# Attention with a routed mixture of experts: weights split ahead in attention, and each routed tile finished and scattered by itself

## What was changed

- A set of buffers (pre_raw, pre_hi, pre_lo) is placed in space that attention leaves free. GpSimd loads the 24 matrices of the eight routed experts during attention, splits each in quarters of 512 columns, and stores both parts to DRAM (parts_d). SyncE later loads an expert's ready parts, 6 MB in two transfers, when its slot is free; nothing is split in the routed stage.
- A row of the sorted buffer gets a 257th column that holds the token's number (4096 in padding rows). These numbers are read back with one transfer of single elements (ids).
- The sum of x1 and the shared expert's output goes from SBUF to DRAM (context_d). For each routed tile GpSimd gathers its 128 tokens' rows from there, VectorE adds the tile's result and takes the statistics, GpSimd makes the reciprocal deviation, VectorE scales, and GpSimd scatters the rows to the output. The second sorted buffer and the last loop over blocks are gone.
- Three moves: the normalise, transpose and router steps of block 1 go from attention's last turn to the shared tiles, with block 2's steps drawn closer; the routing generator advances in three places of a shared tile instead of two; the load of the staged rows is issued from ScalarE's queue behind the copy that frees the buffer, instead of from SyncE's behind the store of the tile before.
- The zero filling of the sorted buffer stands behind the stack loads of head 1, and the stack loads of head 1 are out of the loop.

Cut to its core:

```diff
-           KC + 8: [(0, "normalise"), (0, X1_T[0])], KC + 9: [(0, X1_T[1]), (0, ROUTER)],
-           KC + 10: [(1, CTX_T[0])], KC + 11: [(1, CTX_T[1])], KC + 12: [(1, PROJECT[0])], KC + 13: [(1, PROJECT[1])],
-           KC + 15: [(1, "normalise"), (1, X1_T[0]), (1, X1_T[1]), (1, ROUTER)]}
-A_PLACES = {(0, 0): CTX_T[0], (0, 2): CTX_T[1], (1, 0): PROJECT[0], (1, 2): PROJECT[1],
-            (2, 0): "normalise", (2, 1): X1_T[0], (2, 2): X1_T[1], (3, 0): ROUTER}
+           KC + 8: [(0, "normalise"), (0, X1_T[0])], KC + 9: [(0, X1_T[1])], KC + 10: [(0, ROUTER)],
+           KC + 11: [(1, CTX_T[0])], KC + 12: [(1, CTX_T[1])], KC + 13: [(1, PROJECT[0])], KC + 14: [(1, PROJECT[1])]}
+NEXT_A = {(0, 0): CTX_T[0], (0, 2): CTX_T[1], (1, 0): PROJECT[0], (1, 2): PROJECT[1],
+          (2, 0): "normalise", (2, 1): X1_T[0], (2, 2): X1_T[1], (3, 0): ROUTER}
+A_PLACES = {}
+for a_block in range(EARLY_A, NBLK):
+    for (tile_j, tile_at), a_k in NEXT_A.items():
+        A_PLACES[(a_block - EARLY_A) * JB + tile_j, tile_at] = (a_block, a_k)
+A_PLACES.update({(0, 0): (1, "normalise"), (0, 1): (1, X1_T[0]), (0, 2): (1, X1_T[1]), (1, 0): (1, ROUTER),
+                 (1, 1): (2, CTX_T[0]), (1, 2): (2, CTX_T[1]), (2, 0): (2, PROJECT[0]), (2, 1): (2, PROJECT[1]),
+                 (2, 2): (2, "normalise"), (3, 0): (2, X1_T[0]), (3, 1): (2, X1_T[1]), (3, 2): (2, ROUTER)})
+LAST_A = max(A_PLACES)
...
-    sorted_x_d = scratch("sorted_x_d", ((ROUTED_TILES + 1) * P, EMBD), FP32)
-    sorted_y_d = scratch("sorted_y_d", (ROUTED_TILES * P, EMBD), FP32)
+    sorted_x_d = scratch("sorted_x_d", ((ROUTED_TILES + 2) * P, XR), FP32)
+    context_d = scratch("context_d", (BATCH, SEQ, EMBD), FP32)
+    parts_d = scratch("parts_d", (EXPERTS, P, 2, 3 * WCOLS), FP32)
...
+            def load_parts(e):
+                slot = (e + 1) % SLOTS
+                for part in range(2):
+                    sp.dma_start(w_parts[:, slot, part, :, :].rearrange("p m n -> p (m n)").bitcast(FP32), parts_d[e, :, part, :]).then_inc(parts_loaded, 16)
+            def parts_there(e):
+                sp.wait_ge(parts_loaded, 32 * (e + 1))
+                sp.sem_inc(w_split, 1)
+            sp.wait_ge(pre_stored, EXPERTS * 3 * 2 * 16)
             for a in range(NBLK):
                 if a:
                     sp.wait_ge(a_out, a * A_STEPS - A_STEPS + PROJECT[1] + 1)
@@ -607,40 +633,37 @@
                     sp.wait_ge(av_done, HEADS * BATCH * KC + CREDIT_AV)
                 for g in range(QB):
                     sp.dma_start(x_res_of(a)[g * VCOLS:(g + 1) * VCOLS, :, :], by_group(x_in, a, g)).then_inc(x_res_loaded, 16)
-            def load_stage(t, src):
+                if a == EARLY_A:
+                    load_parts(0)
+                if a == EARLY_A + 1:
+                    sp.wait_ge(w_split, 1)
+                    parts_there(0)
+            def store_context(a):
+                sp.wait_ge(y_evac, a * JB + JB + 1)
+                for g in range(QB):
+                    sp.dma_start(by_group(context_d, a, g), context[g * VCOLS:(g + 1) * VCOLS, a * JB:(a + 1) * JB, :]).then_inc(context_stored, 16)
...
-            def store_y(t):
-                sp.wait_ge(y_evac, TILES + t + 2)
-                sp.dma_start(sorted_y_d[bass.ds(t * P, P), :], y_sb[:, :]).then_inc(y_stored, 16)
-            sp.wait_ge(zero_filled, 2 * 16)
+                sp.dma_start(x_stage[:, :], sorted_x_d[t * P:(t + 1) * P, 0:EMBD]).then_inc(stage_loaded, 16)
+            for a in range(NBLK - 1):
+                store_context(a)
+            sp.wait_ge(zero_filled, 16)
             sp.wait_ge(scattered, TILES * 16)
+            load_stage(0)
+            load_stage(1)
+            store_context(NBLK - 1)
+            sp.dma_start(ids[:, 1:1 + ROUTED_TILES].bitcast(FP32), sorted_x_d[0:ROUTED_TILES * P, EMBD:EMBD + 1].rearrange("(t p) c -> p (t c)", p=P),
+                         allow_slow_non_contiguous=True).then_inc(ids_loaded, 16)
             sp.wait_ge(route_ready, 1)
-            load_stage(0, sorted_x_d[0:P, :])
-            load_stage(1, sorted_x_d[P:2 * P, :])
-            def turn(t):
-                load_stage(t + 1, sorted_x_d[bass.ds((t + 1) * P, P), :])
-                store_y(t - 1)
-            last = last_tile(sp)
-            with sp.Fori(1, SURE_TILES) as t:
-                turn(t)
-            with sp.Fori(SURE_TILES, ROUTED_TILES) as t:
-                with sp.If(last + 1 > t):
-                    turn(t)
-            store_y(last)
...
+            for e in range(1, EXPERTS):
+                if e >= SLOTS:
+                    tiles_done = sp.value_load(expert_end[0:1, e - SLOTS:e - SLOTS + 1], min_val=TILES + 1, max_val=TILES + ROUTED_TILES)
+                    sp.wait_ge(f2_done, tiles_done)
+                load_parts(e)
+                parts_there(e)
...
+            for e in range(EXPERTS):
+                for m, src in enumerate(expert(e)):
+                    n = 3 * e + m
+                    pool.dma_start(pre_raw[:, :].rearrange("p (c n) -> p c n", c=CB if m < 2 else IC),
+                                   src.rearrange("(c p) n -> p c n", p=P)).then_inc(pre_loaded, 16)
+                    if n:
+                        pool.wait_ge(pre_stored, n * 2 * 16)
+                    pool.wait_ge(pre_loaded, n * 16 + 16)
+                    for q in range(WCOLS // BLK):
+                        cols = slice(q * BLK, (q + 1) * BLK)
+                        step(nc.gpsimd.tensor_tensor(pre_hi[:, cols], pre_raw[:, cols], one_col[:, :].to_broadcast([P, BLK]), ALU.mult))
+                        step(nc.gpsimd.tensor_tensor(pre_lo[:, cols], pre_raw[:, cols], pre_hi[:, cols], ALU.subtract))
+                    for part, pre in enumerate((pre_hi, pre_lo)):
+                        pool.dma_start(parts_d[e, :, part, m * WCOLS:(m + 1) * WCOLS], pre[:, :].bitcast(FP32)).then_inc(pre_stored, 16)
...
-                    fetch(1, expert(0), 1)
-                if EARLY_A <= a < EARLY_A + 3:
-                    split(1, 1, a - EARLY_A)
-            pool.wait_ge(zero_filled, 2 * 16)
+                    for b in range(BATCH):
+                        for g in range(QB):
+                            step(nc.gpsimd.iota(x1[g * VCOLS:(g + 1) * VCOLS, x1_of(b * KC):x1_of(b * KC) + KC, EMBD].bitcast(INT32),
+                                                pattern=[[VCOLS, KC]], base=b * SEQ + g * BLK, channel_multiplier=1))
+            pool.wait_ge(zero_filled, 16)
             pool.wait_ge(pos_ready, 1)
             for t in range(TILES):
                 pool.indirect_dma_start(out=sorted_x_d[:, :], out_offset=bass.IndirectOffsetOnAxis(ap=token_pos[:, t:t + 1], axis=0),
                                         in_=x1[:, x1_of(t), :], in_offset=None).then_inc(scattered, 16)
-            for e in range(1, EXPERTS):
-                if e == 1:
-                    pool.wait_ge(route_ready, 1)
-                    pool.wait_ge(y_evac, TILES + 1)
-                    pool.wait_ge(scattered, TILES * 16)
-                elif e >= SLOTS:
-                    tiles_done = pool.value_load(expert_end[0:1, e - SLOTS:e - SLOTS + 1], min_val=TILES + 1, max_val=TILES + ROUTED_TILES)
-                    pool.wait_ge(w_split, e)
-                    pool.wait_ge(f2_done, tiles_done)
-                slot = (e + 1) % SLOTS
-                fetch(e + 1, expert(e), slot)
-                for m in range(3):
-                    split(e + 1, slot, m)
-            all_stored = pool.value_load(expert_end[0:1, EXPERTS:EXPERTS + 1], min_val=(SURE_TILES + 1) * 16, max_val=(ROUTED_TILES + 1) * 16)
-            pool.wait_ge(w_split, EXPERTS + 1)
-            pool.wait_ge(y_stored, all_stored)
-            def gather(a):
-                if a >= Y_BUFS:
-                    pool.wait_ge(out_stored[a % Y_BUFS], a // Y_BUFS * (QB * 16))
-                for j in range(JB):
-                    t = a * JB + j
-                    pool.indirect_dma_start(out=y_rows[a % Y_BUFS][:, j, :], out_offset=None, in_=sorted_y_d[:, :],
-                                            in_offset=bass.IndirectOffsetOnAxis(ap=token_pos[:, t:t + 1], axis=0)).then_inc(gathered[a % Y_BUFS], 16)
-            for a in range(2):
-                gather(a)
-            for a in range(NBLK):
-                if a + 2 < NBLK:
-                    gather(a + 2)
-                rstd_of(ln_d, a + 1, a % 2)
+            rows_d = context_d.rearrange("b s c -> (b s) c")
+            out_rows = out.rearrange("b s c -> (b s) c")
+            def pair_of(t):
+                pair = ids[:, t:t + 2] if isinstance(t, int) else ids[:, bass.ds(t, 2)]
+                nc.gpsimd.tensor_copy(id_pair[:, :], pair).then_inc(ids_ready, 1)
+            def gather(t):
+                pool.wait_ge(ids_ready, t + 1)
+                pool.sem_inc(gather_begun, 1)
+                pool.indirect_dma_start(out=c_rows[:, :], out_offset=None, in_=rows_d,
```

(151 more changed lines are left out.)

37 lines of the change are left out of this document (11 added, 26 removed).

## The program it belongs to

```python
x = layernorm(x + attention(x))              # 4096 tokens x 256, fp32
shared = geglu(x, w1s, w2s, w3s)             # (gelu(x @ w1) * (x @ w2)) @ w3, 256 -> 1024 -> 256
idx = argmax(x @ Wg, axis=-1)                # 8 experts
final = sum over e of where(idx == e, geglu(x, W1[e], W2[e], W3[e]), 0)
out = layernorm(x + shared + final)
```

## The kernel as it stood

| what | value |
|---|---|
| time, median of 3 runs | 1896.69 us (1892.49 to 1897.83) |
| the profiled execution's own time | 1898.24 us |
| its span | 1895.7 us |
| PE busy | 1745.8 us, 92% |
| ScalarE busy | 1161.8 us, 61% |
| VectorE busy | 661.7 us, 35% |
| GpSimd busy | 403.4 us, 21% |
| DMA queue q0 (GpSimd's) | 11248 packets, 39.16 MB, 6.4% of 16 engines' span |
| DMA queue q1 | 124160 packets, 102.21 MB, 27.1% of 16 engines' span |
| split of one matrix on GpSimd (L714, L715; 27 each) | 3613 ns and 4589 ns |
| load of one 1 MB matrix (w_raw) | 7.5 us from issue to landing |

### One profiled run, no edit

How to read it: one execution, slowest core, us unless ns; L and a number is a source line. 1 busy time by engine, 2 the same in 40 slices (tenths; PEclk the granted TensorE clock), 3 DMA queues, 4 the chain that set the end, 5 groups by cost and what they waited for, 6 DMA issues and landing times.

```text
span 1895.7 us, 33337 instructions
## 1 busy us (share of the span) xinstructions
PE 1745.8 (92%) x10895; PEld 970.2 (51%) x10896; DVE 661.7 (35%) x1504; ACT 1161.8 (61%) x1434; POOL 403.4 (21%) x245
## 2 busy tenths in 40 slices
PE   7977999999999999999999989999997999999950
PEld 6822222222222222222222478888886887888840
DVE  6832222222222222222222344444452333333335
ACT  2367999999999999999999522222221222222210
POOL 5325000000000000000000023200024887365026
PEclk9988999999999999999999889999998999999985
DMA  7998432433424334243342020000002434031015
GB/s 188 327 209 242 60 63 36 66 47 51 65 34 66 54 45 66 34 64 59 40 66 45 12 89 12 12 12 12 1 34 70 150 103 150 24 115 67 28 50 144
DMA packets 137778, 142.62 MB, mean 75 GB/s; under 512 B 77792, under 2 KB 112224, under 8 KB 133728
## 3 DMA queue, kind: packets, MB, share of 16 engines
q1 hardware_dynamic: 124160, 102.21, 27.1%
q0 software_dynamic: 11248, 39.16, 6.4%
q10 hardware_dynamic: 2320, 0.57, 0.2%
HBM read 99.50 MB, written 42.40 MB: 75 GB/s over the span
## 4 chain that ended last, share of the span: by engine, by line
PE 81%; POOL 5%; SPq 4%; DMA 3%; issue 2%; DVE 2%; ACT 2%; POOLq 0%; ACTq 0%; DVEq 0%
PE psum L1431 25%; PE psum L1415 21%; PE psum L1506 17%; PE psum L1517 9%; PE psum L1526 3%; POOL y_rows L794 2%; SPq L595 2%; ACT probs L867 2%; POOL sorted_x_d L768 2%; PE psum L1465 2%; PE psum L1340 2%; DMA x_stage<-sorted_x_d 1%; PE psum L1460 1%; PE psum L1470 1%; POOL w_parts L715 1%
## 5 line engine op out<-in xcount | busy, mean ns | idle before, releaser
L867 ACT ACTIVATE probs<-psum 128x1024 f32<-128x1024 f32 x1024 | 942.7, 1134 | 50.4 <-DVE psum L1088 42.8
L1431 PE MATMUL psum<-probs,v_stack 128*32 128x512 f32 x4096 | 550.3, 610 | 0.0
L1415 PE MATMUL psum<-q_stack,k_stack 64*128 64x512 f32 x2048 | 460.2, 496 | 28.4 <-DMA v_stack<-v_d 11.6
L1415 PEld LDWEIGHTS psum<-q_stack,k_stack 64*128 64x128 f32 x2048 | 189.6, 185 | 565.0 <-ACT probs L867 540.2
L1088 DVE TENSOR_TENSOR psum<-psum,band 128x256 f32<-128x256 f32 (+3 forms) x608 | 217.2, 359 | 701.0 <-PE psum L1415 695.1
L1506 PE MATMUL psum<-w_parts,xt_hi 128*128 (+1 forms) x1088 | 349.3, 402 | 8.4 <-issue 3.9
L893 ACT ACTIVATE hidden<-psum 128x512 f32<-128x512 f32 x136 | 81.2, 597 | 335.9 <-PE psum L1506 335.9
L1506 PEld LDWEIGHTS psum<-w_parts,xt_hi 128*128 128x128 f32 x1088 | 201.5, 189 | 59.4 <-issue 16.4
L1506 PE MATMUL psum<-w_parts,xt_lo 128*128 (+1 forms) x544 | 215.2, 396 | 0.0
L1517 PE MATMUL psum<-w_parts,ht_hi 128*128 (+1 forms) x1088 | 204.4, 289 | 4.4 <-issue 2.6
L1174 DVE TENSOR_TENSOR hidden<-hidden,psum 128x512 f32<-128x512 f32 x136 | 93.5, 688 | 289.0 <-ACT hidden L893 289.0
(11 more groups left out here) (180 smaller groups left out, 983.0 us busy)
## 6 DMA issues: line engine op xcount, KB each, us to landing
w_raw<-in_L_ffn_W POOLq DMA_DIRECT2D x24, 1024.0 KB, 7.5
k_stack<-k_d SPq DMA_DIRECT2D x64, 256.0 KB
q_stack<-q_d SPq DMA_DIRECT2D x64, 128.0 KB
k_stack<-k_d SPq DMA_DIRECT2D x64, 128.0 KB
k_stack<-far_d SPq DMA_DIRECT2D x64, 112.0 KB
sorted_x_d<-zeros SPq DMA_DIRECT2D x1, 5120.0 KB, 38.9
x_stage<-sorted_x_d SPq DMA_DIRECT2D x37, 128.0 KB, 2.1
sorted_y_d<-y_sb SPq DMA_DIRECT2D x36, 128.0 KB, 1.7
```

What stands on the lines that cost most here:

```text
L867: nc.scalar.activation(probs[:, at:at + 2, :], score_buf[BUF[n]], ACT.Exp).then_inc(exp_done, 1)
L1415: last = mm(buf[:, slot, :], k_stack[par][group, kc * P:(kc + 1) * P], q_stack[par][group, at:at + BLK], start=True, stop=True)
L1431: last = mm(p_acc[b][VCOLS * qb:VCOLS * (qb + 1), :], v_stack[b][:, kc, :], probs[:, c % RING * QB + 2 * half + slot, :], start=kc == 0, s ...
```

## Measured

Faster: a run takes 3.8% less time than it did.

The changed kernel takes 1823.6 us (median of 4 runs, 1816.94 to 1825.64) against 1895.26 us before (4 runs, 1892.49 to 1897.83). The ratio is 0.9616, with a 95% interval of 0.9591 to 0.9641. The profiled execution took 1824.14 us and has a span of 1822.3 us.

The account below looks back on a forecast made before the run. Attention was taken as bound by ScalarE and PE, routed tiles by PE, with PE idle in the last stretch. 1896.7 - 58 (finish) - 7 (routed stage) + 8 (late stacks) = 1839.7; predicted 1840 us, 1815 to 1862.

Parts of the forecast that it names:

- the main cause: Stretch after the last down projection: PE has nothing to do for 67.7 us; claimed to be the largest term.
- the main term: Stretch after the last down projection: 35 of 36 routed tiles finished beside PE, gain 58 us.
- its two smaller terms: Routed stage: net gain 7 us; attention: 8 us lost on late stack loads.
- the remaining finish: After the last routed tile: its add, statistics, scale and scatter, estimated at 10 us.
- The sign of the term: Attention: 75 MB of weight traffic was to cost time, 8 us on late stacks.
- a net gain of 7 us: Routed stage: earlier routing and staging loads from ScalarE's queue, less the slow read of token numbers, gain 7 us.
- half of PE's waits won back: Routed stage: about half of PE's idle 11.6 us (1440 to 1500) and 9.8 us (next 300 us) regained.
- The read of 4992 single numbers: Sync queue: some 21 us at 66 ns a packet, delaying the first gather and expert 1's loads.
- the late staged rows: Routed stage: largely behind PE's 9.8 us idle; loads issued from ScalarE's queue should help win back about half.
- The other side: Attention: each of 30 stack loads 2.5 us late gives back 75 us, time 1907 us; slower given 0.05.
- The rival: Attention: extra traffic makes 30 stack loads 2.5 us late each, 75 us lost, 1907 us; slower given 0.05.

## Afterwards

### Why the prediction was right on the whole, and where its steps missed

The forecast was 1840 us, within 1815 to 1862; the kernel took 1823.6 us. It named the main cause, but the main term was somewhat too large, and its two smaller terms missed.

**The main cause.** Before, behind the last down projection stood 67.7 us in which PE had nothing: 32 indirect gathers on GpSimd, one about each 1.25 us, with additions, statistics and stores. The change gives each routed tile its own gather, sum and scatter beside PE's work on the next, and leaves one tile's finish: 15.6 us. With this finish alone put back as it was, the changed kernel took 1880.16 us instead of 1823.6 us, and the last stretch 72 us. So this part makes 52 (by the two traces) to 59 (by the ratios) of the 72 us.

**The size of that term.** The forecast put the remaining finish at 10 us and the gain at 58 us. It took 15.6 us, and the gain was 52 us. Some 4.2 us pass between the end of the last matmul and the last scatter, 2.3 us go until it has landed, and the other 9 us lie behind the landing. The trace has a DRAIN of GpSimd there, 8.73 us long, behind which the program ends; it is as long in all six kernels that end with this scatter. The forecast had no term for it. In the kernel before it took 5.51 us and ran beside the last stores. What makes it that long, and whether GpSimd could be done earlier, wasn't tried.

**Attention.** The forecast charged 8 us for stack loads (a head's queries, keys and values) made late by 75 MB of weights' traffic. The charge is nothing. Two exponentials twelve heads apart, at the passages to heads 3 and 15, in the kernel before, and then in the changed kernel, which moves that traffic from 182 to 865 us:

```profile
300.24 1.11 ACT probs L867
...
1006.49 1.11 ACT probs L867
```

```profile
289.62 1.10 ACT probs L934
...
995.85 1.11 ACT probs L934
```

Twelve heads take 706.2 us in both, 58.85 us each. A DMA share of 0.64 and 223 us of splits on GpSimd stayed hidden behind ScalarE and PE. The sign of the term was wrong too, because a step was missing: in the kernel before, the fill of the sorted buffer with zeros (5 MB) was issued ahead of head 1's loads, the issue behind it stood 33.7 us in the sync queue, and PE waited 11.6 us for the loads. The change moves the fill behind these loads, and the forecast did not price that line. With the fill put back in front the kernel took 1839.22 us, 16 us more by the ratios.

**The passage to the shared tiles.** The trace gained another 17.4 us between the passage to head 15 and the first shared tile and gave 4.6 us back in the shared tiles; the forecast had no term for either. With the projection, normalising and router steps of the first blocks at their old places the kernel took 1825.20 us, which the medians don't tell from 1823.6 us; by the ratios it is 4.9 us more, with intervals that overlap. From the passage to head 15 to the last shared tile that kernel took 424.3 us, the one before 430.2 us, and the six that have the moves 417.2 to 420.7 us. So of the 12.8 us in the pair of traces some 3.6 to 7 us belong to these moves. The cause of the other 6 us is open; the execution before went 10 us at a granted clock of 0.50 there, which is the 1.2 GHz level, where the one after had 1.00 and the one with the old places nothing lower than 0.74.

**The routed stage.** The forecast saw a net gain of 7 us there: half of PE's waits won back, less a slow read of the token numbers. What came is +13.3 and -15.3 us. The gain is the routing generator's: with it advanced at two places of a tile instead of three the kernel took 1832.10 us, 9 us more by the ratios. The read of 4992 single numbers, put at 21 us from the mean time of a packet, landed in 4.7 us. The mean of 66 ns is one over packets of 4 bytes to 8 KB; in the trace a packet of 4 bytes took 9 ns, by which the read comes to an estimated 2.8 us on 16 engines, before its landing.

**The late rows.** The loss is a step that the forecast had the wrong way round. It took the late staged rows (the 128 KB transfer that brings a routed tile's rows) for a matter of where they are issued, and had no term for what the new 6 MB loads of an expert's ready weights do to them. Beside such a load a staged row's transfer took 10.4 to 12.4 us in six places, where the four longest had taken 5.4 to 6.2 us before. That is longer than the 9.9 us of a tile, so PE waited in these six places, 10.5 us in all, and the matmuls behind such a wait ran slower:

```profile
1572.05 5.88 PE psum L1576 x24
...
1578.32 10.87 DMA x_stage<-sorted_x_d
...
1590.31 4.53 PE psum L1587 x24
```

A down projection takes 2.83 us at a granted clock of 1.00 and 4.53 us here, where the granted clock from 1590 to 1595 us was 0.66. Beside the loads of experts 3 to 7 such a tile lost 2.8 to 4.2 us, beside that of expert 1 it lost 6.2 us. With the loads of experts 3 to 7 cut to 64 of 6144 columns (their tiles then multiply by what the slot held) the kernel took 1804.13 us. With all bytes moved, but in pieces of 2 KB instead of 24 KB, it took 1797.18 us, PE never waited for a staged row, and a load landed in 16.9 us instead of 15.0. The stretch from first to last routed tile was 356.9 us before, 372.2 us after the change and 346.2 us with the short pieces. So the length of the pieces is the cause and not the bytes. The Trainium skill's page "DMA: Bandwidth & Descriptors", section "Queues, rings and completion order", says that each DMA engine goes round-robin between the queue rows that have work and drains a whole packet of one before it turns to the next. These runs agree in direction, and for the long pieces nearly in size. A piece of 24 KB took 0.91 us on its engine (median in the trace), so a staged row's eight pieces of 1 KB to an engine, each behind one such piece, would be an estimated 7.3 us late: with the 2.1 us that the row takes alone some 9.4 us, where 10.4 to 12.4 us were measured. A piece of 2 KB took 0.09 us, which by the same working gives under 3 us, but up to 7.0 us were measured. What the rest is stays open.

**The other side.** The rival, that each stack load comes late and attention gives back 75 us, did not happen, as the twelve heads show.

**The sum.** Term by term the two traces against the forecast: the finish gained 52 us (forecast 58), attention up to head 15 gained 10.6 us (forecast a loss of 8), the passage and the shared tiles gained 12.8 us (no term), and the routed stage with its start lost 2.0 us (forecast a gain of 7). So the forecast was 31 us short in two places and 15 us over in the two others. The distance of 16 us between forecast and result is what these left of each other, and that part of its closeness is luck.

### What to carry to other kernels

A pass over all the data behind the last matmul is the first thing to look for: what a tile needs of it can be done while the next one computes. Read a diff for instructions that merely change places in a DMA queue; here one bulk fill that held the issues behind it for 34 us cost 16 us, and 75 MB of traffic beside a stage that did not wait for it cost nothing. When a bulk load runs beside small transfers that the critical path awaits, cut its lines into short pieces: here it made the load 1.9 us longer and the kernel 26 us faster. Price small packets by their own size and not by the mean of all.

### What the runs showed of the hardware

- A 5 MB fill was issued in 0.42 us, but the next issue on the same queue stood 33.7 us in the kernel before, and 21.7 us with the fill put back in front: both came through at 163 to 164 us, some 34 us after the fill.
- A DMA share of 0.64 over 400 us of attention left the period of a head at 58.85 us, to the hundredth.
- A 128 KB transfer alone takes 2.1 us; beside a load in 24 KB pieces it took 10.4 to 12.4 us in six places, beside one in 2 KB pieces at most 7.0 us.
- 4992 elements of 4 bytes were read into SBUF in 4.7 us. A packet of 4 bytes took 9 ns, one of 1 KB 46 ns, one of 24 KB 912 ns (medians of the changed kernel's trace), while the mean over all packets of that queue was 71 ns.
- In the six kernels that end with an indirect scatter on GpSimd the span ends some 9 us after that scatter has landed, and 8.73 us of them are a DRAIN of GpSimd. In the kernel before it took 5.51 us, and 9.51 us in the one with the old finish.
